# Masks, stores of x and a first quantisation moved between the stages of a six-block transformer kernel

### What does this kernel compute?

```python
x = _layernorm(x + _L0_attn_ref(x, ...), axis=-1)       # causal attention, convolution, attention
x = _layernorm(x + _L0_xattn_ref(x, ctx_1024, ...), axis=-1)
x = _layernorm(x + _L0_ffn_ref(x, ...), axis=-1)
x = _layernorm(x + _L1_attn_ref(x, ...), axis=-1)       # selective scan
x = _layernorm(x + _L1_xattn_ref(x, ctx_1024, mask_1x1xSxS_fk0, mask_Bx1x1xS_ff1, ...), axis=-1)
x = _layernorm(x + _L1_ffn_ref(x, ...), axis=-1)

def _act_fake_quant(x, clip_factor):                    # in _L0_ffn_ref, for x and for h
    scale = jax.nn.sigmoid(clip_factor) * jnp.max(jnp.abs(x)) / QMAX
    return jnp.clip(_ste_round(x / scale), -QMAX - 1.0, QMAX) * scale
h = _act_fake_quant(jax.nn.silu(gate) * up, clip_down[0])

inv_mask = 1.0 - attention_mask * padding_mask          # in _L1_xattn_ref
scores = scores + mask * -1000000000.0
```

### What was edited?

The masks of a batch are made by GpSimd alone in the first stage (`masks`, once a step, with a lag of 9 steps), and each batch's mask and x are stored there. The mask's share of the second weight pack and the mask rows (four batches at a time) are loaded in that stage behind the first pack. x is loaded in pieces during the first steps instead of by one transfer. At the end of the second stage h and x of batch 0 are loaded; VectorE quantises and rounds that h behind the second scale. In the third stage, batch 0 is not loaded or quantised again.

```diff
-                sp.dma_start(x_all[:, 4:2 * B, :], xv[:, 4:2 * B, :]).then_inc(rest_loaded, 16)
-                sp.dma_start(w1[:, NA:N1], pack1[:, NA:N1]).then_inc(rest_loaded, 16)
...
+        def ff_of(b, n):
+            at = N1 + S * (b % FF)
+            return w1[:, at:at + S * n].rearrange("p (b s) -> p b s", b=n)
...
+        def x_loads(b):
+            return 16 * (1 if b < 4 else 1 + (b - 1) // 3)
...
+                mk, mkt = three(c2("mk"), 2), three(c2("mkt"), 2)
+                fft = c2("fft").rearrange("p (b k) -> p b k", b=B)
+                def masks(b):
+                    k = b % 2
+                    if b == 0:
+                        eng.wait_ge(rest_loaded, 32)
+                        settle(gts(mkt, mkt, PADNEG, None, ALU.mult))
+                    eng.wait_ge(rest_loaded, 16 * (3 + b // 4))
+                    if b > 0:
+                        eng.wait_ge(mask_made[0], b)
+                    settle(gtt(mtmp[:, :, :], mk, ff_of(b, 1).broadcast_to([128, 2, S]), ALU.mult))
+                    if b >= 2:
+                        eng.wait_ge(mask_stored[k], 16 * (b // 2))
+                    gts(biases[k][:, 0, :, :], mtmp[:, :, :], -1.0, PADNEG, ALU.add, ALU.mult).then_inc(mask_made[0], 1)
+                    for kb in (0, 1):
+                        last = gts(biases[k][:, 1, kb, :], mkt[:, kb, :], fft[:, b, kb:kb + 1], -PADNEG, ALU.mult, ALU.add)
+                    last.then_inc(mask_made[1], 1)
...
+                    on(b9, masks)
...
+                xv = x.rearrange("b (k p) c -> p (b k) c", p=128)
+                def load_x(k):
+                    first, n = (2, 2) if k == 0 else (3 * k + 1, 3)
+                    if k > 0:
+                        sp.wait_ge(x_in, 16 * k)
+                    sp.dma_start(x_all[:, 2 * first:2 * (first + n), :], xv[:, 2 * first:2 * (first + n), :]).then_inc(x_in, 16)
+                def load_rest(k):
+                    if k > 0:
+                        sp.wait_ge(rest_loaded, 16 * k)
+                    if k == 0:
+                        sp.dma_start(w1[:, NA:N1], pack1[:, NA:N1]).then_inc(rest_loaded, 16)
+                    elif k == 1:
+                        sp.dma_start(w1[:, NM:N2], pack2[:, NM:N2]).then_inc(rest_loaded, 16)
+                    else:
+                        first = 4 * (k - 2)
+                        if first >= FF:
+                            sp.wait_ge(mask_made[0], first - FF + 4)
+                        sp.dma_start(ff_of(first, 4), ff_rows[:, first:first + 4, :]).then_inc(rest_loaded, 16)
+                def store_x(b):
+                    sp.wait_ge(normed[1], b + 1)
+                    sp.dma_start(x_dram[:, 2 * D * b:2 * D * b + 2 * D],
+                                 x_all[:, 2 * b:2 * b + 2, :].rearrange("p a c -> p (a c)")).then_inc(x_stored, 16)
+                def store_masks(b):
+                    sp.wait_ge(mask_made[0], b + 1)
+                    sp.wait_ge(mask_made[1], b + 1)
+                    sp.dma_start(mask_dram[b], flat(biases[b % 2])).then_inc(mask_stored[b % 2], 16)
...
+                    if 1 <= s < 6:
+                        load_x(s - 1)
+                    if 6 <= s < 11:
+                        load_rest(s - 6)
+                    if s == 15:
+                        load_rest(5)
+                    on(b10, store_x)
+                    on(b11, store_masks)
+                for k in (0, 1):
+                    sp.wait_ge(mask_stored[k], 16 * (B // 2))
+                sp.wait_ge(x_stored, 16 * B)
...
-                        sp.dma_start(w1[:, 128:N2], pack2[:, 128:N2]).then_inc(pack2_loaded, 16)
+                        sp.dma_start(w1[:, 128:NM], pack2[:, 128:NM]).then_inc(pack2_loaded, 16)
...
+                        eng.wait_ge(first_loaded, 16)
+                        settle(ts(hin[:, :], hin[:, :], ssc[:, 3:4], QMAX, ALU.mult, ALU.min))
+                        settle(ts(hin[:, :], hin[:, :], -QMAX - 1.0, ROUND, ALU.max, ALU.add))
+                        ts(hqm[:, :, :].rearrange("p t s -> p (t s)"), hin[:, :], ROUND, None, ALU.subtract)
...
-                def masks(b):
-                    k, n = b % 2, b // 2
-                    if n > 0:
-                        eng.wait_ge(mask_stored[k], 16 * n)
-                    eng.wait_ge(mask_made[0], b + 1)
-                    act(biases[k][:, 0, :, :], products[0][:, :, :], ACT.Identity, bias=hidden[:, 0:1], scale=PADNEG
-                        ).then_inc(mask_used[0], 1)
...
-                eng.wait_ge(rows_loaded, 16)
-                for b in range(B):
-                    if b > 0:
-                        eng.wait_ge(mask_used[0], b)
-                    for qb in (0, 1):
-                        last = gtt(products[0][:, qb:qb + 1, :], mk[:, qb:qb + 1, :], ff_all[:, b:b + 1, :], ALU.mult)
-                    last.then_inc(mask_made[0], 1)
-                    for kb in (0, 1):
-                        last = gtt(products[1][:, kb:kb + 1, :], mkt[:, kb:kb + 1, :],
-                                   fft[:, b:b + 1, kb:kb + 1].broadcast_to([128, 1, S]), ALU.mult)
-                    settle(last)
-                    if b >= 2:
-                        eng.wait_ge(mask_stored[b % 2], 16 * (b // 2))
-                    settle(gts(biases[b % 2][:, 1, :, :], products[1][:, :, :], -1.0, PADNEG, ALU.add, ALU.mult))
-                    eng.nop().then_inc(mask_made[1], 1)
...
-                sp.dma_start(ff_all, ff_rows).then_inc(rows_loaded, 16)
-                sp.dma_start(x_dram, x_all[:, :, :].rearrange("p a c -> p (a c)")).then_inc(x_stored, 16)
-                for b in range(B + LATE):
-                    if b < B:
-                        sp.wait_ge(h_ready[b % 2], b // 2 + 1)
-                        sp.dma_start(h_dram[b], hst[b % 2].rearrange("p t s -> p (t s)")).then_inc(h_stored[b % 2], 16)
-                    if b >= LATE:
-                        m = b - LATE
-                        sp.wait_ge(mask_used[0], m + 1)
-                        sp.wait_ge(mask_made[1], m + 1)
-                        sp.dma_start(mask_dram[m], flat(biases[m % 2])).then_inc(mask_stored[m % 2], 16)
+                for b in range(B):
+                    sp.wait_ge(h_ready[b % 2], b // 2 + 1)
+                    sp.dma_start(h_dram[b], hst[b % 2].rearrange("p t s -> p (t s)")).then_inc(h_stored[b % 2], 16)
+                    if b == 2:
+                        sp.wait_ge(h_stored[0], 16)
+                        sp.dma_start(hin[:, :], h_dram[0]).then_inc(first_loaded, 16)
+                sp.dma_start(xl[:, 0, :, :].rearrange("p k c -> p (k c)"), x_dram[:, 0:2 * D]).then_inc(first_loaded, 16)
                 for k in (0, 1):
                     sp.wait_ge(h_stored[k], 16 * (B // 2))
-                    sp.wait_ge(mask_stored[k], 16 * (B // 2))
-                sp.wait_ge(x_stored, 16)
+                sp.wait_ge(first_loaded, 32)
...
-                    pe.wait_ge(hq_done, b + 1)
+                    if b > 0:
+                        pe.wait_ge(hq_done, b)
...
                 def quantise(b):
-                    eng.wait_ge(h_loaded, 16 * (b + 1))
+                    if b == 0:
+                        return
+                    eng.wait_ge(h_loaded, 16 * b)
```

More of the change, by code:

```diff
@@ L46 @@
 TAPS = 4
-LATE = 3
 SLOTS = 4
@@ L85 @@
 OFF2, N2 = offsets(PACK2)
+NM = OFF2["mk"][0]
+FF = 12
 OFFB, NB = offsets(PACKB)
@@ L266, in program @@
         sil = [bc[:, k, 0:3, :] for k in (2, 3)]
-        products = [mtmp, yv]
-        ff_all = pT[:, :, :, :].rearrange("p k h s -> p (k h s)").rearrange("p (b s) -> p b s", b=B)
         xqf = xs
@@ L342, in program @@
         mask_made = sems2("mask_made")
-        mask_used = sems2("mask_used")
         h_ready = sems2("h_ready")
         h_stored = sems2("h_stored")
-        rows_loaded = sem("rows_loaded")
         x_stored = sem("x_stored")
+        x_in = sem("x_in")
         mask_stored = sems2("mask_stored")
@@ L380, in program @@
         rest_loaded = stack.enter_context(nc.semaphore("rest_loaded"))
+        first_loaded = stack.enter_context(nc.semaphore("first_loaded"))
         all_sems = range(sems[0].num, sems[-1].num + 1)
@@ L571, in transpose_x @@
                     if b >= 2:
-                        pe.wait_ge(rest_loaded, 32)
+                        pe.wait_ge(x_in, x_loads(b))
                     pe_transpose_x(pe, UA["xT", b], x_all[:, 2 * b:2 * b + 2, :])
@@ L1075, in weights @@
                     if part == 0:
-                        eng.wait_ge(rest_loaded, 32)
+                        eng.wait_ge(rest_loaded, 16)
                         for k, name in ((0, "wg"), (3, "wu")):
@@ L1150, in causal @@
                                             channel_multiplier=-1).then_inc(masked["ab".index(t)], 1)
+                mk, mkt = three(c2("mk"), 2), three(c2("mkt"), 2)
[15 more added lines that the diff above has]
+                    last.then_inc(mask_made[1], 1)
                 def bias0(b):
                     if b >= 2:
```

(42 more changed lines are left out.)

### What did one profiled run look like?

The page is one execution under the profiler, slowest core; times in us unless marked ns, Lnnn a source line. Parts: engine busy times, 40 slices in busy tenths (PEclk is TensorE's granted clock), DMA queues, the critical chain, the costliest instruction groups (busy, mean ns, idle before and its releaser), DMA issues.

```text
span 1807.8 us, 40414 instructions
## 1 busy us (share of the span) xinstructions
PE 1491.9 (83%) x14189; PEld 827.9 (46%) x14189; DVE 1320.7 (73%) x2509; ACT 1229.5 (68%) x2589; POOL 1160.4 (64%) x1559
## 2 busy tenths in 40 slices
PE   4899999999998633247889999999999999988964
PEld 2355555555555322123445455554555455544443
DVE  3467778777776347079889999999998999986431
ACT  1367676676666346366678888898888888885552
POOL 0134334344443218498768899999999999885464
PEclk9699999999999655668889999999999999999886
DMA  3111111111110054243333333342333323230100
GB/s 113 39 41 61 41 50 58 38 50 59 40 50 26 19 227 183 81 138 114 107 106 129 118 107 117 100 144 98 114 114 109 124 92 125 90 126 19 30 18 9
DMA packets 129734, 154.48 MB, mean 85 GB/s; under 512 B 26496, under 2 KB 99328, under 8 KB 129024
## 3 DMA queue, kind: packets, MB, share of 16 engines
q1 hardware_dynamic: 129536, 151.90, 25.9%
HBM read 121.44 MB, written 30.41 MB: 84 GB/s over the span
## 4 chain that ended last, share of the span: by engine, by line
PE 23%; POOL 18%; issue 8%; DVE 6%; ACT 3%; DMA 1%; SPq 0%; POOLq 0%; ACTq 0%; DVEq 0%
POOL x_all L2368 5%; POOL dA L2385 3%; PE banks L1568 3%; POOL rstd L2316 3%; PE banks L467 3%; PE banks L1777 2%; PE banks L1615 2%; DVE mxn L2216 2%; PE banks L1642 2%; DVE banks L2158 2%; PE banks L1662 1%; PE banks L1621 1%; PE banks L1644 1%; DVE x_all L2167 1%; POOL ve L2315 1%
## 5 line engine op out<-in xcount | busy, mean ns | idle before, releaser
L2158 DVE TENSOR_TENSOR_SCAN banks<-banks,x_all 128x512 f32<-128x512 f32 x256 | 306.4, 1215 | 21.2 <-POOL x_all L2368 13.7
L2368 POOL TENSOR_TENSOR x_all<-bc,ug 128x1024 f32<-128x1024 f32 x128 | 301.2, 2358 | 25.1 <-DMA bc<-bc_dram 19.7
L1027 DVE TENSOR_REDUCE mxn<-banks 128x4 bf16<-128x1024 f32 (+1 forms) x192 | 230.1, 1220 | 108.5 <-PE banks L614 55.4
L1874 ACT ACTIVATE banks<-step,aneg 128x255 f32<-128x255 f32 x512 | 221.0, 465 | 0.4
L1149 POOL TENSOR_SCALAR_AFFINE_SELECT bc<-bc 128x512 f32<-128x512 f32 x128 | 82.0, 641 | 198.4 <-ACT bc L898 197.4
L2385 POOL TENSOR_TENSOR dA<-x_all 128x512 f32<-128x512 f32 x128 | 164.4, 1285 | 19.3 <-DVE x_all L2167 12.3
L2167 DVE TENSOR_TENSOR x_all<-banks,bc 128x512 f32<-128x512 f32 x256 | 168.4, 676 | 9.6 <-POOL dA L2385 6.5
L2216 DVE TENSOR_REDUCE mxn<-banks 128x4 bf16<-128x1024 f32 x128 | 152.5, 1216 | 21.6 <-PE banks L1621 21.0
L1149 POOL TENSOR_SCALAR_AFFINE_SELECT pT<-pT 128x512 f32<-128x512 f32 x128 | 81.9, 641 | 128.4 <-ACT pT L898 126.2
L1568 PE MATMUL banks<-dA,weights 128*128 128x512 f32 x256 | 146.3, 660 | 17.3 <-POOL dA L2385 16.1
L2000 ACT ACTIVATE pT<-banks 128x1024 f32<-128x1024 f32 x128 | 129.4, 1023 | 41.8 <-PE banks L1648 40.7
(11 more groups left out here) (318 smaller groups left out, 3806.1 us busy)
## 6 DMA issues: line engine op xcount, KB each, us to landing
bc<-bc_dram SPq DMA_DIRECT2D x128, 512.0 KB, 4.4
qks<-rows_dram SPq DMA_DIRECT2D x300, 64.0 KB, 2.4
rows_dram<-hl SPq DMA_DIRECT2D x32, 256.0 KB, 2.4
dA<-rows_dram SPq DMA_DIRECT2D x128, 64.0 KB, 2.4
h_dram<-bc SPq DMA_DIRECT2D x16, 384.0 KB, 2.3
hin<-h_dram SPq DMA_DIRECT2D x16, 384.0 KB, 3.1
weights<-in_pack_dram SPq DMA_DIRECT2D x1, 4105.0 KB, 12.7
rows_dram<-hin SPq DMA_DIRECT2D x32, 128.0 KB, 1.8
```

The lines of the kernel that those rows point to most:

```text
L1027: done(reduce_(rows[:, :, at:at + n], double(u).rearrange("p j (g s) -> p j g s", g=n), AX_X, ALU.max, negate=True), evac, u)
L1874: last = act(states(u)[:, n, 1:S], step[b % 2][:, e, 1:S], ACT.Exp, scale=aneg[:, at:at + 1])
L2158: nc.vector.tensor_tensor_scan(h, h, bx[:, g % 2, 512 * e:512 * e + 512], 0.0, ALU.mult, ALU.add).then_inc(scan_done, 1)
L2368: gtt(bx[:, g % 2, :].rearrange("p (e n s) -> p e n s", e=2, n=2), bc[:, g % SLOTS, 0:2, :].unsqueeze(1).broadcast_to([128, 2, 2, S]), ug[ ...
```

### What were the times without the change?

| | |
|---|---|
| time, median of 3 runs | 1808.8 us (1807.31 to 1809.73) |
| profiled execution, its own time | 1809.52 us, span 1807.8 us |
| PE (TensorE) busy | 1491.9 us, 83% |
| DVE (VectorE) busy | 1320.7 us, 73% |
| ACT (ScalarE) busy | 1229.5 us, 68% |
| POOL (GpSimd) busy | 1160.4 us, 64% |
| first stage, from the span's start to the scale | 0 to about 641.7 us |
| second stage with its scale | 641.7 to about 730.7 us |
| third stage, with the second scale ahead of it | from 730.7 us |

### Did it help?

Change in run time: -0.64%.

The changed kernel takes 1793.83 us (median of 16 runs, 1780.1 to 1810.23) and the kernel before 1804.04 us (16 runs); the ratio is 0.9936, 95% interval 0.9912 to 0.9959. It is faster, but by 0.6% where 1.7% was forecast. A repeat gave 1795.77 us, ratio 0.9975 (0.9947 to 1.0004), an interval that does not exclude an equal time. The first profile of the changed kernel caught a disturbed execution of 1810.23 us, so its stages are read from a profile of the repeat (1790.45 us).

The account below looks back on a forecast made before the run. The prediction took PE to bound the attention stage and VectorE to be full in the feed-forward batches. Its terms, -31 (feed-forward) - 7.3 + 1.5 + 6.3 - 0.5, summed to -31 us: 1777.8 us, range 1769 to 1788.

Parts of the forecast that it names:

- The step that failed: Attention (first) stage: GpSimd has room for 2.6 us of mask work per batch, PE bounds the stage; +1.5 us.
- The rival: Attention stage: mask work delays GpSimd's causal passes and scalings and slows VectorE; about +70 us, 1846 us; chance of slower 0.02.
- The wait for the first h store: Feed-forward (second) stage's start: large transfers leave the queue, 1 us of VectorE's 13.53 us wait remains; -12.5 us.
- The steady part of the second stage: Feed-forward batches: without GpSimd's masks, VectorE needs about 2.8 us per batch, not 3.2 on average; -6 us.
- Behind the last reduction: Feed-forward stage's end: GpSimd's masks go, only a store's landing and the barrier, about 4.5 us, remain; -12.5 us.
- The first batch of the third stage: Last stage's start: load and rounding come before, VectorE adds three passes, about 2.3 us; -7.3 us.
- The last two batches' masks and a store at the first stage's end: Attention stage's end: masks of 2 x 2.7 us, then a store's landing, stand before the barrier; +6.3 us.
- The start: Attention stage's start: SyncE no longer queues the large loads; -0.5 us.

### Why was the prediction wrong?

**The forecast and what came.** Forecast was 1777.8 us, with 1769 to 1788 as the range, from a kernel of 1808.8 us: 31 us less. The direction was right; the measured 1793.83 us lies above the range. Over 16 runs the kernel before took 1804.04 us, 4.8 less than the forecast started from, so the gain is 10.2 us, a third of the one forecast.

**The step that failed** was the first stage's: "GpSimd has room for 2.6 us of mask work per batch of some 33 us; PE bounds the stage, so I add 1.5." It priced the arithmetic and put the new transfers at nothing. In a profile of the changed kernel the stage's last maximum of x starts at 663.70 us, before at 639.97: 23.7 us later, for a forecast of 1.5 (28.6 against a second profile of the kernel before, 635.15), although the stage's start came 0.8 us earlier.

**The main cause** is where SyncE issues the new transfers (pieces of x, mask rows, stores of x and masks): between the loads of the keys and of the queries of the batch that TensorE needs next. With these transfers issued in the middle of the step, in the time in which SyncE otherwise waits, and nothing else changed, the kernel took 1766.75 us instead of 1795.77, 29.0 us less. Moving the loads alone gave 12.9 us, the stores alone 18.9 (about 11 and 17 as ratios to the kernel before; which of the two costs more is not shown, since their runs overlap). The cost comes in three parts:
- TensorE waited 9.7 us for query loads between 60 and 560 us, against 2.9 and 4.2 us in two profiles before and 2.2 with the transfers moved. In one step the four query loads were issued 1.5 us later, behind 0.9 MB, and TensorE stood 1.68 us. The Trainium skill, DMA: Bandwidth & Descriptors, section Queues, rings and completion order, says that on each of the DMA engines "descriptors are consumed in ring order"; the trace agrees, with a median of 3.6 us to landing for these loads against 2.3 for the key loads issued ahead of the new transfers, and 2.3 for the same query loads with the transfers moved.
- The mask store is issued late as well, so GpSimd stood up to 5.7 us in its mask work for a free buffer; its scaling, ScalarE's normalised x and TensorE's next transpose came late (5.3 us of TensorE's waits between 60 and 560 us, none listed with the stores moved, and none without the mask arithmetic of 14 batches either: it takes both).
- Such pauses can also cost clock. The step from 483.3 to 523.5 us took 40.20 us at a mean granted clock of 0.92, against 34.40 before and 34.00 with the transfers moved, both at 1.00: 3.8 us of waiting and 2.55 us of slower matmuls. TensorE was busy 1.09 us of the 4 from 503 to 507 us, and from 507 to 513 us the granted clock was 0.50. The Trainium skill, TensorE: Matmul & The Clock Gate, section Part 1: The HAM clock gate, says that recent activity sets this clock; the fall after the pauses agrees. Over the stretch from 60 us to this step's end (463.5 us, and 445.9 with the transfers moved), TensorE's idle time fell from 28.7 to 17.0 us with the transfers moved and its busy time by 5.9; as two profiles of the kernel before differ by 6.7 us in that busy time, the clock's share of the whole stage is not shown.

**The rival**, that GpSimd's mask work itself holds up the stage, was named in the prediction as the way to a slower kernel, at +70 us. Without that arithmetic for 14 of 16 batches the kernel took 1785.67 us, 10.1 us less, some 3.5 of them at the stage's end, and the 9.8 us of waiting for queries stayed. With the transfers moved the full arithmetic is there and the kernel is another 18.9 us faster. The work is a smaller cost, and not the main cause.

**What held, term by term:**
- The wait for the first h store: forecast to fall from 13.53 to 1 us, it fell to 1.71.
- The steady part of the second stage: forecast 6 us less, measured 7.6 (36.3 instead of 43.9). VectorE's two quantising passes take 0.35 and 0.30 us on average instead of 0.69 and 0.55, 6.6 us over the 11 batches in that stretch. The Trainium skill, GPSIMD Engine Reference, section Specifications, says that GpSimd shares its SBUF interfaces with VectorE; the trace agrees, with 0.81 us for a pass beside GpSimd's work and 0.34 with GpSimd silent.
- Behind the last reduction: forecast 12.5 us less, measured 12.5 (5.5 instead of 18.0 from its start). The second stage as a whole went from 89.0 to 57.0 us, 32 less for a forecast of 31.
- The first batch of the third stage: forecast 7.3 us less, measured 8.1 (`down` starts 4.8 us after the scale's reduction instead of 12.9). The three added passes take 0.61, 0.56 and 0.56 us, 1.73 together and not 2.3. The whole stage was 17.5 us shorter than in the first profile of the kernel before and 8.8 shorter than in the second; what goes beyond the first batch there is a difference between executions.
- The last two batches' masks and a store at the first stage's end: forecast 6.3 us more, measured 6.6 (8.4 instead of 1.8 between the last maximum and the scale). The start: forecast 0.5 us less, measured 0.8 (TensorE's first transpose at 10.76 instead of 11.56).

With the transfers moved the ratio to the kernel before is 0.9814 (0.9777 to 0.985); the sum of the forecast, 1777.8 over 1808.8, is 0.983. Its first stage ends 8.2 us later than in the first profile of the kernel before and 12.9 later than in the second, for a forecast of 7.3. The miss lies in the one term, as far as such profiles can tell; that the two ratios agree to 0.2% is in part luck.

### What carries over to other kernels?

When work moves into another stage, price its transfers by their place in the issuing engine's order, not by bandwidth: the first stage moved only 60 GB/s, and issuing the transfers ahead of just-in-time loads cost 29.0 us of the some 40 that the change gave in the second stage and the first batch of the third. Look for a place where that engine waits anyway, and issue stores whose landing frees a buffer early enough for the engine that waits for it. A bounding TensorE that is 96 to 97% busy has no room: in one step two pauses of 3.8 us together made it 5.8 us longer.

### What did the runs show that was not expected?

- The changed kernel varies more from run to run than the one with its transfers moved: 16 runs from 1780.1 to 1810.23 us against 6 runs from 1763.43 to 1768.93. In the profile of the 1810.23 us execution the first stage ended at 692.2 us instead of the repeat's 672.1; the other two stages took 56.7 and 1059.6 us, as in the repeat. Waits of 1 to 2 us that sometimes bring the clock down and sometimes do not would do that, but it is not shown, and they cannot be all of it: the kernel before, without the new transfers, also ranged from 1791.42 to 1812.69 us over 16 runs.
- Two profiles of the unchanged kernel differ by 8.7 us in the third stage and 4.7 us in the first. One profile is too little to read a difference of that size from.
